# Two transformer layers with attention, recurrence and two expert stages: the first stage reordered, pad writes moved, last sums on one engine

## The chip, the cores and the metric

The kernel runs on one core of one Trainium2 chip. The metric is the device time of one execution in microseconds (us); lower is better. TensorE (PE), VectorE (DVE), ScalarE (ACT), GpSimd (POOL) and the DMA queue engine (SP) run one program each and wait for one another by semaphores.

## What is computed

The input x is [2, 1024, 128], float32: two batches of 1024 tokens, 16 tiles of 128 tokens in all. The reference, cut to its four stages (`conv3_over_tokens` stands for its three shifted products):

```python
x = x + attention(layernorm(x), w_qkv, w_proj, b_proj, w_dwc, b_dwc)
x = x + experts0(layernorm(x), router_w, w1, w2)
x = x + recurrence(layernorm(x), Wa, Wx, ba, bx, Lam)
x = x + experts1(layernorm(x), router_scale, router_w, gating_w, linear_w, per_expert_scale)

# attention, 16 heads of 8
q, k = norm(relu(q) + eps), norm(relu(k) + eps); q, k = norm(q**3), norm(k**3)
kv  = einsum('bhnd,bhne->bhde', k, v)
z   = 1 / (einsum('bhnd,bhd->bhn', q, k.sum(axis=2)) + eps)
out = einsum('bhnd,bhde,bhn->bhne', q, kv, z)
out = out + conv3_over_tokens(out) + b_dwc
return out @ w_proj.T + b_proj
# experts: 8 experts, the best 2 of each token, weighted by their softmax
```

`kv` and `z` sum over all tokens of a batch, so no output of a batch can be had before all its keys.

## The kernel before

Everything is float32. The attention works in groups of four tiles (g = 0 to 3; groups 0 and 1 are batch 0), and each engine's order is written out by hand. For a group: DVE takes statistics (`stats_in0`), ACT the square root (`deviation`), DVE the reciprocal (`scale`), DVE (groups 0 and 1, `norm`) or ACT (groups 2 and 3, `norm_late`) the normalised rows XN; TensorE turns them (`turn`, L730), ACT copies them to XNT (`turned`); TensorE makes keys (`project_k`, L740), values (`project_v`, L753) and queries (`project_q`, L747); ACT takes relu and square (`squares_k`, `squares_q`), DVE the cube and the head sums (`keys`, `queries`), TensorE the sum `kv_sum` (L774). After both groups of a batch DVE makes KVX (`kv_block`, L1233); then in three pieces of 3, 3 and 2 tiles: `attend` (L787), `attended` (L1242, L1245), `turn_out` (L794), a copy on ACT, and `output` (L804), the product with w_proj and the convolution in one, whose result DVE adds to X (`projected`), with the statistics of the next norm.

The router of layer 0 isn't a product on the finished rows: its logits are a part from the old rows (`old_logits`, L764, eight products a batch) plus a part that comes out of `output`. `setup_sums` (L710 to L712) and `setup_bias` (L718 to L720) make, once, the column sums and bias rows that these need. `spin` (L703) issues products of ones that nothing reads.

For each batch of eight tiles DVE then picks the best two experts (`dve_route`), TensorE counts ranks (`pe_rank`, L641 to L650), DVE makes slot numbers (`dve_slots`, L999 to L1002) and weights (`dve_weights`, L1017 to L1030), ACT makes the normalised rows PBF (`row_norm`) and their second copy (`act_second`), and POOL scatters the 16 row blocks to DRAM (`pool_scatter`, L301). When both batches are counted, DVE makes the table of 39 slot tiles (`dve_table`; row numbers at L1085).

The expert stages go through these 39 tiles. SP (`sp_ffn`) loads a tile (L228) after reading its row from the table (L225), and writes a block of pad rows behind the region of each expert (L235). Tiles 0 to 8 hold rows of batch 0 alone and are loaded early (EARLY is 9); tile 9 and later wait for the second batch's scatters and for all eight pads:

```python
            for j in range(EARLY):
                load(j)
                if j < EXPERTS:
                    ...
                    sp.dma_start(slots_d[l][bass.ds(row, P), :], PAD[:, :]).then_inc(s[f"pads_{l}"], 16)
            sp.wait_ge(s[f"scat1_{l}"], 16 * BT * TOP)
            sp.wait_ge(s[f"pads_{l}"], 16 * EXPERTS)
```

For a tile TensorE turns the rows (`xpose`, L663), makes the up product (L670, 8 passes) and the down product of the tile before (L680, 8 passes in layer 0, 4 in layer 1); it issues `xpose(a + 1)` ahead of `up(a)`. A float32 product counts as two passes in the profile. POOL writes the results to DRAM (L309). At the end SP loads both results of each token (BQ, L247), DVE adds them to X (`dve_residual`, L1132 and L1136) with, for groups 1 and 3, the two results first added on POOL (`pool_sum`, L317), and SP stores (L276).

## Time and profile before

| | |
|---|---|
| three runs, us | 345.45 (median), 344.13, 345.76 |
| the profiled execution, us | 345.77 |
| its span, us | 343.9 |
| busy: PE, DVE, ACT, POOL | 269.8 (78%), 189.8 (55%), 134.8 (39%), 168.0 (49%) |
| PE busy with spins (L703) | 55.4 us, 392 passes |
| mean granted TensorE clock | 0.88 of full speed |
| DMA moved | 30.44 MB, mean 88 GB/s |

Busy times overlap, so their shares don't say what sets the end; the chain of waits does. The profile shows, for every stretch of idle time, who ended it ("<-"). The granted clock of TensorE is 1.00 (2.4 GHz) or 0.50 (1.2 GHz). "SPq", "ACTq" and the like are the DMA-issuing side of an engine. Stages by the trace: attention and routing of layer 0 until 82, its experts until 166, recurrence and routing of layer 1 until 249, its experts until 321, then the last sums and stores.

### The profile page before, as it was taken

To read this page: it belongs to the slowest core of one execution; us is meant where nothing else is said; L and a number is where in the kernel's file an instruction comes from. 1 tells how busy PE (TensorE), PEld (TensorE's weight loads), DVE (VectorE), ACT (ScalarE), POOL (GpSimd) and SP (SyncE) were. 2 spreads that over 40 slices of the span, in tenths; PEclk is the share of its full clock that TensorE was granted. 3 is DMA by queue.
4 is the path that set the end of the run, shared out by engine and by line. 5 is a ranking of instruction groups with operands and counts; after the bars stand their busy time and mean duration, and the time that the engine had idled before them with its cause. 6 is when DMAs were issued, how large, how long until landed. Compare 5 with 4: busy or idle time off the path is not lost.

```text
span 343.9 us, 7260 instructions
## 1 busy us (share of the span) xinstructions
PE 269.8 (78%) x1998; PEld 251.6 (73%) x1998; DVE 189.8 (55%) x660; ACT 134.8 (39%) x307; POOL 168.0 (49%) x194
## 2 busy tenths in 40 slices
PE   6889576920799999999996788789968799999200
PEld 6878565820789999999983557779958799999100
DVE  3488786667233444444139998875834265565040
ACT  2264780180234444444202853304114366666100
POOL 4000037706776545455324424288777776666320
PEclk9999878965699999999998896995898899999855
DMA  7999001101443332211080000011134343321291
GB/s 210 164 396 388 6 16 56 51 8 52 104 112 98 88 88 66 69 37 35 3 243 3 2 0 0 10 39 39 48 94 118 102 109 99 97 77 43 56 283 30
DMA packets 35977, 30.44 MB, mean 88 GB/s; under 512 B 5055, under 2 KB 32074, under 8 KB 35938
## 3 DMA queue, kind: packets, MB, share of 16 engines
q1 hardware_dynamic: 30672, 21.16, 22.3%
q0 software_dynamic: 4544, 8.47, 7.4%
q10 hardware_dynamic: 722, 0.34, 0.4%
q8 instruction: 18, 0.29, 0.4%
q14 instruction: 21, 0.17, 0.2%
HBM read 18.31 MB, written 12.55 MB: 90 GB/s over the span
## 4 chain that ended last, share of the span: by engine, by line
PE 44%; DVE 18%; issue 9%; SPq 9%; DMA 8%; POOL 5%; ACT 3%; POOLq 0%; ACTq 0%; DVEq 0%
PE bank L670 14%; PE bank L680 11%; DMA BQ<-expert_out 3%; PE bank L804 3%; PE bank L703 2%; POOL expert_out L309 2%; SPq L225 2%; PE bank L629 2%; SPq L234 2%; SPq L228 2%; PE bank L663 2%; SPq L235 2%; DMA expert_out<-YS,XS 2%; DMA XS<-slots 2%; POOL slots L301 2%
## 5 line engine op out<-in xcount | busy, mean ns | idle before, releaser
L301 POOL DMA_INDIRECT slots<-PBF,SL x64 | 65.6, 1025 | 81.7 <-issue 60.6
L309 POOL DMA_INDIRECT expert_out<-YS,XS x78 | 76.8, 985 | 47.8 <-DVE YS L1106 28.7
L670 PE MATMUL bank<-XT,WS 128*128 128x128 f32 x624 | 86.6, 284 | 0.0
L670 PEld LDWEIGHTS bank<-XT,WS 128*128 128x128 f32 x624 | 79.4, 199 | 0.6 <-DVE WS L1100 0.4
L680 PE MATMUL bank<-W,H 128*128 x468 | 66.4, 279 | 0.6 <-DVE H L1112 0.6
L680 PEld LDWEIGHTS bank<-W,H 128*128 128x128 f32 x468 | 60.0, 196 | 0.8 <-issue 0.8
L703 PE MATMUL bank<-ONES 128*128 128x128 f32 x392 | 55.4, 310 | 1.3 <-POOL NEGHALF L330 1.0
L703 PEld LDWEIGHTS bank<-ONES 128*128 128x128 f32 x392 | 53.7, 224 | 1.4 <-POOL NEGHALF L330 1.0
L1100 DVE COPY WS<-W 128x512 f32 x78 | 34.7, 444 | 34.9 <-issue 29.0
L403 ACT ACTIVATE XT<-bank 128x128 f32<-128x128 f32 x78 | 21.3, 273 | 42.9 <-PE bank L663 42.9
L663 PE MATMUL bank<-IDENT,XS 128*128 128x128 f32 x78 | 22.9, 294 | 18.7 <-DMA XS<-slots 18.6
L437 ACT ACTIVATE H<-bank 128x512 f32<-128x512 f32 x39 | 23.3, 597 | 26.1 <-PE bank L670 26.1
L1106 DVE TENSOR_SCALAR YS<-bank,XS 128x128 f32<-128x128 f32 x39 | 13.7, 351 | 31.2 <-PE bank L680 30.0
L1112 DVE TENSOR_TENSOR H<-bank,G 128x256 f32<-128x256 f32 x39 | 16.5, 424 | 20.5 <-PE bank L680 10.3
L663 PEld LDWEIGHTS bank<-IDENT,XS 128*128 128x128 f32 x78 | 11.5, 147 | 21.1 <-DMA XS<-slots 11.2
L441 ACT ACTIVATE G<-bank 128x256 f32<-128x256 f32 x39 | 14.9, 383 | 21.8 <-PE bank L670 21.4
L403 ACT ACTIVATE XNT<-bank 128x512 f32<-128x512 f32 x12 | 6.9, 592 | 38.0 <-PE bank L614 32.8
L284 POOL TENSOR_TENSOR RSTD<-VE,NEGHALF 128x4 f32<-128x4 f32 x8 | 8.6, 1080 | 15.2 <-DVE VE L918 15.2
L447 ACT ACTIVATE YS<-bank,XS 128x128 f32<-128x128 f32 x39 | 14.3, 367 | 4.4 <-PE bank L680 2.1
L317 POOL TENSOR_TENSOR BQ<-BQ 128x512 f32<-128x512 f32 x4 | 5.0, 1260 | 19.2 <-DMA BQ<-expert_out 19.2
L804 PEld LDWEIGHTS bank<-WKX,O 128*128 128x128 f32 x96 | 11.4, 190 | 0.5 <-issue 0.5
L1132 DVE TENSOR_TENSOR X<-X,BQ 128x512 f32<-128x512 f32 x4 | 2.7, 686 | 16.3 <-DMA BQ<-expert_out 16.3
(211 smaller groups left out, 343.7 us busy)
## 6 DMA issues: line engine op xcount, KB each, us to landing
W<-in_wpack SPq DMA_DIRECT2D x14, 512.0 KB, 10.9
XS<-slots SPq DMA_DIRECT2D x78, 65.0 KB, 1.9
BQ<-expert_out SPq DMA_DIRECT2D x16, 256.0 KB, 4.8
slots<-PAD SPq DMA_DIRECT2D x32, 65.0 KB, 4.3
expert_out<-YS,XS POOLq DMA_INDIRECT x78, 2.3
X<-in_x SPq DMA_DIRECT2D x4, 256.0 KB, 6.3
slots<-PBF,SL POOLq DMA_INDIRECT x64, 2.4
out<-X SPq DMA_DIRECT2D x4, 256.0 KB, 2.5
```

Of the source, the lines that this page charges most:

```text
L301: nc.gpsimd.indirect_dma_start(slots_d[l][:, :], bass.IndirectOffsetOnAxis(SL[:, l, t, k:k + 1], 0), PB[:, k, t, :], None, bounds_check=XR ...
L309: nc.gpsimd.indirect_dma_start(ys_d[l][:, :], bass.IndirectOffsetOnAxis(XS[a % NXS][:, CH:CH + 1].bitcast(i32), 0), YS[a % NYS][:, :], Non ...
L403: nc.scalar.activation(dst, src, ACT.Copy).then_inc(s[sm], 1)
L437: nc.scalar.activation(H[a % 2][:, :], bank[2 + a % 3][:, :], ACT.Gelu).then_inc(s["gel"], 1)
L441: nc.scalar.activation(G0[a % 2][:, :], bank[2 + a % 3][:, 0:HID1], ACT.Gelu_apprx_tanh).then_inc(s["gel"], 1)
L663: nc.tensor.transpose(bank[a % 2][:, 0:P], XS[a % NXS][:, 0:CH], IDENT[:, :]).then_inc(s["xt_ps"], 1)
L670: last = nc.tensor.matmul(bank[2 + a % 3][:, ks], WS[a % 2][:, ks], XT[a % 2][:, :], start=True, stop=True)
L680: last = nc.tensor.matmul(bank[5 + a % 2][:, 0:CH], H[a % 2][:, k * P:(k + 1) * P], down_w[:, bass.ds(e, 1), k, :], start=(k == 0), stop=( ...
L703: mm(free[:, 0:P], ONES[:, :], ONES[:, :], start=True, stop=True)
L804: last = mm(piece_bank[p][:, i * PX:(i + 1) * PX], O[:, b, at:at + P], WKX[:, k, :], start=(k == 0), stop=(k == 2))
L1100: V.tensor_copy(WS[a % 2][:, :].unsqueeze(1), up_w[:, bass.ds(e, 1), :]).then_inc(s["staged"], 1)
L1112: V.tensor_tensor(H[a % 2][:, 0:HID1], bank[2 + a % 3][:, HID1:2 * HID1], G0[a % 2][:, :], ALU.mult).then_inc(s["gated"], 1)
```

## The change

It makes these edits. In the start of the first stage TensorE runs 14 spins instead of 10, then the first turn, and the weight sums (`setup_sums`, `setup_bias`) come behind the products of the first groups; the six spins between them go. `output` of batch 0 comes ahead of `project_k(2)`. The old logits are made in two halves of four, between the turn_outs. 52 spins are added: 6 ahead of batch 0's rank sums, 5 and 5 among the products of batch 1's keys, 16 ahead of and 20 behind batch 1's rank sums. On ACT the work of group 2 and 3 moves behind the routing of batch 0. Of the eight rows of a batch to be normalised for the scatter, five stay on ACT and three go to DVE (`rows_rest`), and the weights are made ahead of the slots. The rank sums of batch 0 use another bank, so the attention of batch 1 waits until DVE has read them (`early`). In both expert stages the pads are written two by two behind the third load. TensorE takes the second transpose behind the first up product. At the very end DVE adds all eight results, POOL none. The diff, cut to its core:

```diff
-        rank_bank = [[bank[1], bank[2]], [bank[4], bank[5]]]
+        rank_bank = [[bank[5], bank[2]], [bank[4], bank[5]]]
...
-            for j in range(EARLY):
+            sp.wait_ge(s[f"padrow_{l}"], 1)
+            for j in range(3):
                 load(j)
...
+            for e in range(EXPERTS):
+                row = sp.value_load(CNTI[0:1, l, 0, e:e + 1], min_val=e * REG, max_val=e * REG + TOKENS)
+                sp.dma_start(slots_d[l][bass.ds(row, P), :], PAD[:, :]).then_inc(s[f"pads_{l}"], 16)
+                if e % 2 == 1:
+                    load(3 + e // 2)
+            for j in range(7, EARLY):
+                load(j)
...
             pool_ffn(pool, 1)
-            for g in range(1, GROUPS, 2):
-                pool_sum(pool, 1, g)
...
             deviation(0, 0, TG)
+            turned(0)
+            deviation(0, TG, 2 * TG)
+            squares_k(0)
+            turned(1)
+            squares_q(0)
             act.wait_ge(s["set1_ps"], 1)
             act_copy(act, SETUP[:, 0:17 + EXPERTS], bank[7][:, 0:17 + EXPERTS], "set1")
...
+            squares_k(1)
+            squares_q(1)
+            deviation(0, 2 * TG, 3 * TG)
...
             row_norm(0, 5)
             act_exps(act, 0, 0)
-            row_norm(5, BT)
             act_second(act, 0, 0)
+            squares_k(2)
+            turned(3)
+            squares_q(2)
             squares_k(3)
             squares_q(3)
...
-                if a + 1 < B + SLOT_TILES:
+                if a > B and a + 1 < B + SLOT_TILES:
                     xpose(a + 1)
                 up(a)
+                if a == B:
+                    xpose(a + 1)
...
-            if g % 2 == 0:
+            if l == 1 or g % 2 == 0:
                 v.wait_ge(s[f"yl{g}_{l}"], 16 * TOP)
...
+            def rows_rest(b):
+
+                first = b * BT + 5
+                v.wait_ge(s["x1a"], 3 * (b + 1))
+                v.wait_ge(s["rs1"], b + 1)
+                for t in range(first, (b + 1) * BT):
+                    ins = V.tensor_scalar(PB[:, 0, t, 0:CH], xrow(t), MV[:, 1, t, 0:1], RSTD[:, 1, t:t + 1],
+                                          ALU.subtract, ALU.mult)
+                ins.then_inc(s["rowd"], 1)
...
             keys(0)
-            scale(0, 2 * TG, 3 * TG, 3)
+            setup_columns()
             keys(1)
+            scale(0, 2 * TG, 3 * TG, 3)
             queries(0)
             queries(1)
...
             dve_route(v, 0, 1, chain)
+            rows_rest(1)
+            dve_weights(v, 0, 1, chain)
             dve_slots(v, 0, 1, chain)
-            dve_weights(v, 0, 1, chain)
             dve_table(v, 0, chain)
```

Three places of the order. First TensorE, at the start of the program, before (bank is the output in PSUM; ONES is the spins' operand, XN the rows to turn, VR and BQ the values and keys of a kv_sum):

```order
L703 MATMUL bank<-ONES 128x128 x10
L710 MATMUL bank<-RW,ONES 128x16
L711 MATMUL bank<-COLS,WP 128x1
L712 MATMUL bank<-ROWS,ONES 128x8
L703 MATMUL bank<-ONES 128x128 x4
L718 MATMUL bank<-IDENT,BT 128x128
L719 MATMUL bank<-RWC,BT 128x8
L720 MATMUL bank<-RWC,WP 128x8
L703 MATMUL bank<-ONES 128x128 x2
L730 MATMUL bank<-IDENT,XN 128x128 x4
L740 MATMUL bank<-WQKV,XNT 128x128 x4
```

and the same place in the changed kernel:

```order
L704 MATMUL bank<-ONES 128x128 x14
L731 MATMUL bank<-IDENT,XN 128x128 x4
L741 MATMUL bank<-WQKV,XNT 128x128 x4
L754 MATMUL bank<-WQKV,XNT 128x128 x4
L731 MATMUL bank<-IDENT,XN 128x128 x4
L748 MATMUL bank<-XNT,WQKV 128x512
L711 MATMUL bank<-RW,ONES 128x16
L712 MATMUL bank<-COLS,WP 128x1
L713 MATMUL bank<-ROWS,ONES 128x8
L741 MATMUL bank<-WQKV,XNT 128x128 x4
L776 MATMUL bank<-VR,BQ 128x144 x4
```

The first turn has moved ahead of all weight sums, and the second half of the sums (L719 to L721) stands further back, ahead of the second kv_sum.

Second, TensorE from the end of batch 0's output product on, before (M and MC are the selection and its running count, OTM the attended rows):

```order
L804 MATMUL bank<-WKX,O 128x136 x15
L753 MATMUL bank<-WQKV,XNT 128x128 x4
L730 MATMUL bank<-IDENT,XN 128x128 x4
L641 MATMUL bank<-M,NLOWER 128x64
L642 MATMUL bank<-MC,ONES 128x64
L648 MATMUL bank<-MC,ONES 128x8
L740 MATMUL bank<-WQKV,XNT 128x128 x4
L747 MATMUL bank<-XNT,WQKV 128x512
L774 MATMUL bank<-VR,BQ 128x144 x4
L753 MATMUL bank<-WQKV,XNT 128x128 x4
L774 MATMUL bank<-VR,BQ 128x144 x4
```

and now, from the ranks on:

```order
L704 MATMUL bank<-ONES 128x128 x6
L640 MATMUL bank<-M,NLOWER 128x64
L641 MATMUL bank<-MC,ONES 128x64
L647 MATMUL bank<-MC,ONES 128x8
L741 MATMUL bank<-WQKV,XNT 128x128 x4
L748 MATMUL bank<-XNT,WQKV 128x512
L704 MATMUL bank<-ONES 128x128 x5
L776 MATMUL bank<-VR,BQ 128x144 x4
L754 MATMUL bank<-WQKV,XNT 128x128 x4
L704 MATMUL bank<-ONES 128x128 x5
L776 MATMUL bank<-VR,BQ 128x144 x4
```

Six spins stand ahead of the rank sums and twice five between the products of batch 1's keys; the other products keep their order here.

Third, ACT from the exponents of batch 0's routing on, before (PBF are the rows to scatter, BQ and SQ queries or keys and their squares, O the turned attention rows):

```order
L421 ACTIVATE EX<-EX 128x64
L510 ACTIVATE PBF<-X,NB,RSTD 128x128 x3
L403 ACTIVATE PBF<-PBF 128x8x128
L481 ACTIVATE BQ<-bank 128x512
L485 ACTIVATE SQ<-BQ,EPSC 128x512
L489 ACTIVATE BQ<-bank 128x512
L493 ACTIVATE SQ<-BQ,EPSC 128x512
```

and now:

```order
L423 ACTIVATE EX<-EX 128x64
L404 ACTIVATE PBF<-PBF 128x8x128
L483 ACTIVATE BQ<-bank 128x512
L487 ACTIVATE SQ<-BQ,EPSC 128x512
L404 ACTIVATE XNT<-bank 128x512
L491 ACTIVATE BQ<-bank 128x512
L495 ACTIVATE SQ<-BQ,EPSC 128x512
L483 ACTIVATE BQ<-bank 128x512
L487 ACTIVATE SQ<-BQ,EPSC 128x512
```

The keys of group 2, the copy of the turned group 3 and the queries of group 2 have come behind the second copy (PBF<-PBF); three row norms are gone from ACT.

## Rows read from the trace of the kernel before

**Rows 1.** Timeline, 0 to 25 us; columns: start us, us, engine, line, operation, [idle before <-releaser].
```profile
5.60 0.38 DVE L1161 BATCH_NORM_AGGREGATE MV<-ST 128x2 f32<-128x6 f32 x4
...
6.63 1.11 DVE L1178 TENSOR_SCALAR XN<-X,MV,RSTD 128x128 f32<-128x128 f32 x4
...
12.74 0.86 DVE L1159 BATCH_NORM_STATS2 ST<-X 128x6 f32<-128x128 f32 x4
...
14.26 0.60 ACT L403 ACTIVATE XNT<-bank 128x512 f32<-128x512 f32 x1 [2.87 <-PE bank L730]
...
17.55 0.69 DVE L1211 SCALAR_TENSOR_TENSOR BQ<-BQ,SQ 128x512 f32<-128x512 f32 x1 [3.54 <-ACT SQ L485]
...
20.42 1.22 PE L774 MATMUL bank<-VR,BQ 128*128 128x144 f32 x8 [1.12 <-DVE VR L1224]
...
22.37 1.02 PE L747 MATMUL bank<-XNT,WQKV 128*128 128x512 f32 x2
...
23.23 1.85 PE L764 MATMUL bank<-RWC,XNT 128*128 128x8 f32 x16
...
24.06 0.72 ACT L493 ACTIVATE SQ<-BQ,EPSC 128x512 f32<-128x512 f32 x1
```

**Rows 2.** Timeline, 25 to 50 us: end of batch 0, its route, the next keys.
```profile
26.20 0.29 DVE L1233 TENSOR_TENSOR KVX<-bank,HEADM 128x128 f32<-128x128 f32 x1 [0.30 <-PE bank L774]
...
39.10 0.25 DVE L1161 BATCH_NORM_AGGREGATE MV<-ST 128x2 f32<-128x6 f32 x2
...
43.39 0.69 PE L641 MATMUL bank<-M,NLOWER 128*128 128x64 f32 x2 [4.26 <-DVE MC L969]
...
44.70 2.05 PE L740 MATMUL bank<-WQKV,XNT 128*128 128x128 f32 x8
...
46.54 1.78 PE L747 MATMUL bank<-XNT,WQKV 128*128 128x512 f32 x2
```

**Rows 3.** Timeline, 49.5 to 70 us: batch 1.
```profile
55.18 0.29 DVE L1233 TENSOR_TENSOR KVX<-bank,HEADM 128x128 f32<-128x128 f32 x1 [0.87 <-PE bank L774]
...
55.61 3.53 PE L787 MATMUL bank<-KVX,BQ 128*128 128x144 f32 x16 [0.47 <-DVE KVX L1235]
...
62.49 5.81 PE L804 MATMUL bank<-WKX,O 128*128 128x136 f32 x48
...
69.60 0.25 DVE L1161 BATCH_NORM_AGGREGATE MV<-ST 128x2 f32<-128x6 f32 x2
```

**Rows 4.** Timeline, 70 to 108 us: routing of batch 1, table, first expert tiles.
```profile
75.96 0.22 DVE L999 TENSOR_TENSOR SP<-bank,EBASE 128x64 f32<-128x64 f32 x1 [2.02 <-PE bank L650]
...
77.89 0.19 DVE L1030 TENSOR_TENSOR PBF<-PR 128x16 f32<-128x16 f32 x1
...
83.48 0.36 SPq L228 DMA_DIRECT2D XS<-slots  x1
```

**Rows 5.** Chain, 99 to 106 us, in order of time: start us, us, what.
```profile
100.91 2.87 DMA slots<-PAD
...
104.58 1.88 DMA XS<-slots
```

**Rows 6.** Chain, 0 to 160 us: two tiles of layer 0 at full clock.
```profile
106.83 0.90 PE bank L670 x8
...
108.73 0.89 PE bank L670 x8
```

**Rows 7.** Timeline, 240 to 262 us: layer 1's first load.
```profile
249.89 0.36 SPq L228 DMA_DIRECT2D XS<-slots  x1
```

**Rows 8.** Timeline, 258 to 276 us: expert tile 7 of layer 1.
```profile
268.97 0.33 PE L663 MATMUL bank<-IDENT,XS 128*128 128x128 f32 x1 [2.01 <-DMA XS<-slots]
```

**Rows 9.** Chain, 256 to 344 us: tiles 9 and 10 of layer 1 transposed.
```profile
273.73 0.11 PE bank L663
...
275.18 0.11 PE bank L663
```

**Rows 10.** Timeline, 318 to 344 us: the last sums.
```profile
334.68 0.69 DVE L1136 TENSOR_TENSOR X<-X,BQ 128x512 f32<-128x512 f32 x1 [1.42 <-POOL BQ L317]
```

More of the change, by code:

```diff
@@ L534, in _ @@
                 attention_out(0, p)
-            squares_k(2)
             deviation(0, 3 * TG, TILES)
-            squares_q(2)
             norm_late(3)
-            turned(3)
             deviation(1, 0, BT)
@@ L755, in project_v, with old_logits @@
                 last.then_inc(s["v"], 1)
-            def old_logits(b):
-                if b == 0:
+            def old_logits(b, first, end):
+                if b == 0 and first == 0:
                     pe.wait_ge(s["bcols"], 2)
                     pe.wait_ge(s["xnT"], 2)
-                for t in range(BT):
+                for t in range(first, end):
                     g = b * BG + t // TG
@@ L830, in _ @@
             turn_out(0, 0)
+            old_logits(0, 0, 4)
             turn_out(0, 1)
+            old_logits(0, 4, BT)
+            turn_out(0, 2)
+            for p in range(3):
+                output(0, p)
             project_k(2)
-            turn_out(0, 2)
-            output(0, 0)
-            project_q(2)
-            output(0, 1)
-            output(0, 2)
             project_v(2)
             turn(3)
+            project_q(2)
+            pe.wait_ge(s["x1a"], 1)
+            spin(6, bank[6])
             pe_rank(pe, 0, 0)
@@ L1286, in _ @@
             scale(0, 3 * TG, TILES, 4)
-            for p in range(3):
-                projected(0, p)
+            projected(0, 0)
+            biased(2)
+            projected(0, 1)
+            projected(0, 2)
             scale(1, 0, BT, 1)
@@ L1305, in _ @@
             kv_block(1)
+            biased(3)
             for p in range(3):
                 attended(1, p)
[L1308 to L1309 removed]
             old_part(1)
```

65 lines of the change are left out of this document (28 added, 37 removed).

## The prediction

> **What bounds the kernel now.** I read the chain of waits first, for which engine ends each stage, then the timelines of the stages the change touches, then the chain over the first expert tiles, and last the timeline of the end. The profiled execution took 345.77 us (span 343.9); the sum below is made against it. The median of the runs, 345.45, lies 0.3 under it. Less than 0.5% (1.7 us) is what a measurement of this kernel can't tell from no change.
>
> The reader is to see four places. (1) At the start the first transposed group is copied to XNT only at 14.26, although its norm ends at 7.74 [rows 1]: TensorE does the weight sums first, which wait for a DMA and for ACT and DVE in turn. (2) Batch 0 is done at 39.35 and batch 1 at 69.85 (the last aggregates [rows 2, 3]); between, TensorE waits 4.26 us for the routing and comes back at half clock (project_k, eight passes, takes 2.05 us, project_q 1.78 [rows 2]; the 48 passes of the output product take 5.81, 0.12 each, at full clock [rows 3]), and the attention of batch 1 is again at half clock (3.53 us for 16 passes [rows 3]). (3) From the table on, SP issues loads and pad writes in turn: first load at 83.48, last pad at 100.91, 15 places at 1.16 us, and tile 9 waits for that pad to land (2.87) and then for its own load (issued 104.58, 1.88) [rows 4, 5]. (4) At the end DVE waits 1.42 us for POOL's sum [rows 10].
>
> **The change part by part.** Times are of the changed kernel on the clock of this trace.
>
> *Weight sums behind the first turn, fourteen spins.* Norm 0 ends at 7.74 as before; the turn follows at about 8. Group 1 then binds: statistics 0.86 + 0.38, 0.65 to the norm (from 5.98, where the aggregates of group 0 end, to 6.63), norm 1.11, so 10.9; statistics of group 2 to 12.1 [rows 1]. keys(0) takes 2.75 (from 17.55 until just before kv_sum starts at 20.42 [rows 1]): 14.9. The column setup, three operations of about 0.2 like the short ones of [rows 4]: 15.4. keys(1): 18.2. Here a new wait appears: the square root of group 2 now stands behind squares_q(1) on ACT, and TensorE reaches that product 3.0 us after kv_sum(0) starts (20.42 to 23.39 [rows 1]), at 17.9; relu and square add 1.4 (to 24.78, where L493 ends [rows 1]), the root 0.3: 19.6. Scale 0.4 and two queries of 0.7: 21.3. kv_sum(1) no longer has the 1.85 us of old logits ahead of it [rows 1] and is done by 19.7. So KVX of batch 0 starts at 21.3, not 26.20 [rows 2]: **4.9 gained**.
>
> *Output product ahead of batch 1's keys, half logits.* The four-and-four logits lie in TensorE's waits for DVE between the turn_outs; some 0.4 of their 1.85 sticks. In batch 1, DVE's chain through attended with TensorE's turn_outs gives an output start 7.3 after KVX (55.18 to 62.49 [rows 3]); without the 1.1 of half clock (below) and with 0.4 instead of 1.1 of logits it is 5.5, so 26.8. The end follows the output's start by 7.36 (62.49 to 69.85 [rows 3]), DVE's three pieces; biased(2), an addition of 0.7 like the one of [rows 10], is put among them and adds 0.2 beyond its waits: 34.4, not 39.35. The 4.9 stays, nothing is added, as the work taken out of TensorE's way was not what DVE waited for.
>
> *Routing and the keys behind it.* Without turned(3) ahead of the root ACT is free 0.25 earlier; the selection is ready at 38.2, the exponents' input at 38.5. rows_rest adds three norms of 0.28 on DVE (1.11 for four [rows 1]): 39.4. On ACT the second copy takes about 1.0 from there (an estimate: 1,024 columns where XNT's 512 take 0.60 [rows 1]), squares_k(2), moved behind it, 1.4, turned(3) 0.6: 42.4. Only then can TensorE start project_k(3), against 44.70 [rows 2]: of 4.9 only 2.3 is left on this engine. TensorE has nothing from the rank sums (done 38.9) to 42.4. In the trace the same hole in front of the same products let the clock fall. So I take it that project_k(3) starts at half clock in spite of the six spins, and that the ten spins moved behind it are then work in its way. project_k, project_q, ten spins, kv_sum(2), project_v: 52 passes by 0.12 is 6.2 us at full clock, kv_sum(3) at 48.6. At half clock for 4.7 us (43.39 to about 48 in the trace, project_q's end being 48.32 [rows 2]) 2.3 is lost: 50.9, plus kv_sum 1.2: KVX of batch 1 at 52.1, against 55.18 [rows 3]: 3.1. The ends of that cost are 1.5 and 3.2, so KVX at 51.3 to 53.0.
>
> *Attention of batch 1.* With spins right ahead I expect full clock: 16 passes of a little over 0.12 are 2.2 instead of 3.53 [rows 3], of which DVE's chain passes on 1.1. Output starts 5.5 after KVX, and the rest keeps its 7.36. Batch 1 ends at 65.0 against 69.85. A half-clock stretch may also fall on TensorE's two-microsecond hole ahead of turn(2); for that I take 0.3 off: **4.6 gained**, bounds 3.3 and 5.7.
>
> *Weights before slots, warm rank.* DVE idles 2.02 ahead of the slots now [rows 4]. The slots take 0.8 from 75.96, so the weights 1.3, to 78.08, where L1030 ends [rows 4]. rows_rest, 0.84, and these 1.3 fill the wait and 0.1 more; what follows comes 1.3 early, less the overrun and hand-overs: **1.1 gained** for table and scatters alike. The sixteen spins buy nothing more, as DVE is later than the rank sums.
>
> *Pads later, both layers.* The issue count is the same, 17 ahead of tile 9. Tile 6's load moves from place 12 to 14, the last pad from 15 to 13, so it lands before load 9 is due. But tiles 3, 4 and 5 come 3.5 us apart and TensorE needs 1.9 per tile of layer 0 [rows 6]; it stands until load 6, place 14: 83.48 + 14 by 1.16 + 1.9 = 101.6, then three tiles of 1.9: tile 9 is transposed at 107.3, against 106.5 now (104.58 + 1.88 [rows 5]). What the earlier pad saves, the late load 6 takes. Places at 1.11 us, as in layer 1, would make it 106.6. With a chance that half clock (2.05 for eight passes [rows 2]) slows part of those three tiles, by up to 1.7: **0.9 lost**, bounds 0.1 and 2.5. Layer 1, same count from its first load at 249.89 [rows 7]: load 6 lands at 267.4, three tiles of 1.45 (273.73 to 275.18 [rows 9]): 271.8 against 273.73, if the clock is full. But here TensorE has 1.45 of work in each 3.3 us, and behind the 2.01 stall before tile 7 [rows 8] it fell to half (tiles 7 and 8 take 4.76 to tile 9, where two at full clock take 2.90), so I take it fallen: 1.7 to 3.4 lost, **0 net**, bounds 1.9 gained and 1.5 lost.
>
> *Transpose behind the first up.* Tile 0's product starts 2 us earlier; the wait for load 6 covers it: 0.
>
> *Last sums on DVE.* DVE's wait of 1.42 for POOL's sum goes, but for some 0.1 of it the data isn't there, and one more DVE addition of 0.69 takes its place [rows 10]: **0.6 gained**. Group 1's falls inside waits for data.
>
> Sum: -4.6 - 1.1 + 0.9 + 0 - 0.6 = -5.4. 345.77 - 5.4 = 340.4; with the runs' median a little under the profiled one, **340.2**.
>
> **The rivals.**
> (a) *The expert stage starts clean.* Places at 1.11, full clock on tiles 6 to 9 of both layers: 0.8 and 1.9 more, **337.5**. For: in the trace full clock survived TensorE's short stalls of layer 0. Against: the stalls now are three times as long. 0.15.
> (b) *The batch 1 keys eat the gain.* Half clock through all 52 passes and the attention: 0.9 more there, 1.1 for the attention, 0.5 for output: **342.7**. For: it is what the trace did. Against: ten spins. 0.12.
> (c) *The start doesn't do what it says.* If TensorE is not at full clock by 8 us, the first turn, keys and values are slow as before; DVE's chain through group 1 hides some, 2 of 4.9 goes: **342.4**. 0.06.
> (d) *Slower: half clock from tile 3 on.* At half clock a tile of layer 0 takes 3.8, more than the 3.5 between loads, so TensorE never stands and never catches up; if the clock doesn't come back before tile 9, six tiles from 91 make it 113.7, 7.2 late; in layer 1 four tiles by 2.9 from 267.4 end 2.5 late. 9.7 against 6.3 gained: **349**. It decides once some five tiles of layer 0 run slow. For: TensorE waits before each of them. Against: an engine busy throughout came back to full clock in every stage of this trace (after 43.39 by 49, [rows 2]). 0.05.
>
> Rival (d) is also what a section of the Trainium skill describes: "TensorE: Matmul & The Clock Gate", "HAM oscillation", has a kernel whose products between two DMA waits are short, and every one of its tiles starts throttled. By that rule the time is (d)'s or near it; by this trace's layer 0, where tiles waiting for loads still ran at full clock, it is the forecast's.
>
> **How the numbers follow.** Forecast 0.62, (a) 0.15, (b) 0.12, (c) 0.06, (d) 0.05. The forecast's own bounds, ends of the unknown costs not all at once, are 338.2 to 342.2. The range takes in (a), (b) and (c): 336.8 to 343.2. Faster by over 0.5% means under 343.7: all but (d) and the upper edge of (b) and (c), 0.89; within 0.5%: 0.06; slower: 0.05.
>
> **What would show it.** XNT's first copy near 8; KVX at 21.3 and about 52; last aggregates near 34.4 and 65; DVE's scale(2) waiting for ACT near 18 to 19.5; project_k(3) near 2 us for its eight passes; slots after weights; pads' wait gone at tile 9 but TensorE waiting for loads 4, 5 and 6; no POOL row in the last 20 us. The prediction is wrong if batch 1's KVX comes later than 53.5, or if tile 9 of layer 0 comes more than 3 us later behind the first load than the 23 us it takes now.

## The result and the profile after

The changed kernel takes **332.0 us**, median of 4 runs (330.22 to 332.9), against 345.34 for the kernel before on the same chip: ratio 0.9595, 95% interval 0.9544 to 0.9646. The forecast was 340.2, range 336.8 to 343.2: right in direction, less than half the gain. The profiled execution took 331.88 us (before 345.77), its span is 330.1 (343.9), so there are 13.8 us to find. Two later groups of runs give the same kernel 330.8 and 331.2, ratios 0.9582 and 0.9615. Some executions run slower at a lower granted clock; the ratios leave them out, which matters most in run 2, where two of its four executions, the profiled one among them, are of that kind.

Both traces read at the same marks, in order of time:

| mark | before | after | gained so far | forecast so far |
|---|---|---|---|---|
| batch 0's last aggregate ends | 39.35 | 34.65 | 4.7 | 4.9 |
| batch 1's last aggregate ends | 69.85 | 63.85 | 6.0 | 4.6 |
| first load of layer 0 | 83.48 | 76.21 | 7.3 | 5.7 |
| layer 0, tile 9 transposed | 106.50 | 100.70 | 5.8 | 4.8 |
| POOL's last scatter of layer 0 | 167.83 | 161.97 | 5.9 | 4.8 |
| first load of its results | 171.32 | 164.15 | 7.2 | 4.8 |
| first load of layer 1 | 249.89 | 241.53 | 8.4 | 4.8 |
| POOL's last scatter of layer 1 | 321.76 | 314.41 | 7.4 | 4.8 |
| last output issued | 335.39 | 327.43 | 8.0 | 5.4 |
| end of the span | 343.9 | 330.1 | 13.8 | 5.4 |

The last line is the surprise: 5.8 of the 13.8 us come after the last instruction that computes anything. The timeline of the end of the changed kernel (answers to [rows 10]):

```profile
314.41 0.97 POOL L312 DMA_INDIRECT expert_out<-YS,XS  x1 [0.33 <-issue]
316.57 4.99 SPq L250 DMA_DIRECT2D BQ<-expert_out  x8
325.99 0.69 DVE L1143 TENSOR_TENSOR X<-X,BQ 128x512 f32<-128x512 f32 x1 [0.19 <-DMA BQ<-expert_out]
326.72 0.69 DVE L1147 TENSOR_TENSOR X<-X,BQ 128x512 f32<-128x512 f32 x1
```

The last residual ends at 327.41, 2.7 us ahead of the span's end, and the last output takes 2.3 to land. Before, the last residual ended at 335.37 [rows 10] and the span at 343.9. What lies there is told by each engine's closing instructions, which nobody wrote: the profile books them under line 75, `with ctx:`, the block that holds the program. Before:

```profile
L75 POOLq DRAIN  x1: 10370/10370/10370, 333.3 to 333.3; - x1
L75 SPq COMPARE_BRANCH  x1: 41/41/41, 337.7 to 337.7; - x1
L75 SPq EVENT_SEMAPHORE  x1: 17/17/17, 343.9 to 343.9; - x1
```

After:

```profile
L75 POOLq DRAIN  x1: 10250/10250/10250, 314.2 to 314.2; - x1
L75 SPq COMPARE_BRANCH  x1: 41/41/41, 329.8 to 329.8; - x1
L75 SPq EVENT_SEMAPHORE  x1: 17/17/17, 330.1 to 330.1; - x1
```

(Durations in ns, then first and last start.) SP's branch is where it has seen the output land. Before, it stood at 337.7 and the closing semaphore at 343.9: POOL's closing instruction, a DRAIN, had begun with POOL's last sum at 333.35 and took 10.37 us, to 343.7. In the changed kernel POOL's last instruction is the scatter at 314.41, the drain is over at 324.4, and the end follows the output by 0.4.

The start, on DVE and TensorE of the changed kernel (answers to [rows 1 to 3]; rows of ACT, DVE and PE put together in order of time):

```profile
8.16 0.60 ACT L404 ACTIVATE XNT<-bank 128x512 f32<-128x512 f32 x1 [1.85 <-PE bank L731]
20.18 0.18 DVE L1182 RECIPROCAL RSTD<-SD 128x4 f32<-128x4 f32 x1 [1.40 <-ACT SD L474]
21.68 0.28 DVE L1244 TENSOR_TENSOR KVX<-bank,HEADM 128x128 f32<-128x128 f32 x1
34.40 0.25 DVE L1172 BATCH_NORM_AGGREGATE MV<-ST 128x2 f32<-128x6 f32 x2
42.44 2.08 PE L741 MATMUL bank<-WQKV,XNT 128*128 128x128 f32 x8 [3.18 <-ACT XNT L404]
48.05 1.05 PE L754 MATMUL bank<-WQKV,XNT 128*128 128x128 f32 x8
51.30 0.29 DVE L1244 TENSOR_TENSOR KVX<-bank,HEADM 128x128 f32<-128x128 f32 x1 [0.81 <-PE bank L776]
51.73 2.23 PE L791 MATMUL bank<-KVX,BQ 128*128 128x144 f32 x16 [0.47 <-DVE KVX L1246]
63.60 0.25 DVE L1172 BATCH_NORM_AGGREGATE MV<-ST 128x2 f32<-128x6 f32 x2
```

They show XNT's copy at 8.16 instead of 14.26, the new wait for the square root ahead of 20.18, project_k(3) at half clock (2.08 us for eight passes), project_v at full clock (1.05) and the attention at full clock (2.23 for its 16 passes, 3.53 before). Then the routing, where DVE's wait ahead of the slots is gone [rows 4], and SP's queue with TensorE's waits (answers to [rows 4, 5]):

```profile
69.78 0.19 DVE L1040 TENSOR_TENSOR PBF<-PR 128x16 f32<-128x16 f32 x1
69.87 0.22 DVE L1009 TENSOR_TENSOR SP<-bank,EBASE 128x64 f32<-128x64 f32 x1
```

```profile
76.21 2.57 SPq L228 DMA_DIRECT2D XS<-slots  x3
79.55 1.48 SPq L234 DMA_DIRECT2D slots<-PAD  x2
81.86 0.36 SPq L228 DMA_DIRECT2D XS<-slots  x1
92.73 17.53 SPq L228 DMA_DIRECT2D XS<-slots  x16
```

```profile
87.61 0.33 PE L662 MATMUL bank<-IDENT,XS 128*128 128x128 f32 x1 [1.19 <-DMA XS<-slots]
91.48 0.33 PE L662 MATMUL bank<-IDENT,XS 128*128 128x128 f32 x1 [1.74 <-DMA XS<-slots]
94.95 0.33 PE L662 MATMUL bank<-IDENT,XS 128*128 128x128 f32 x1 [1.35 <-DMA XS<-slots]
```

Load 6 is issued at place 14, 16.5 us behind the first (1.18 a place), and TensorE waits before tiles 4, 5 and 6, as forecast.

### The profile page after: what moved, and what is told of

Its sections match the earlier page's. It is cut to its first block, busy times and chain, and to the rows that moved or that the text cites. A ratio compares the mean times of both kernels' runs of the same rounds, so it can differ in the third digit from the quotient of the medians.

```text
span 330.1 us, 7467 instructions
## 1 busy us (share of the span) xinstructions
PE 273.6 (83%) x2098; PEld 256.5 (78%) x2098; DVE 192.5 (58%) x668; ACT 132.6 (40%) x301; POOL 165.8 (50%) x192
## 3 DMA queue, kind: packets, MB, share of 16 engines
HBM read 18.31 MB, written 12.55 MB: 93 GB/s over the span
## 4 chain that ended last, share of the span: by engine, by line
PE 48%; DVE 17%; SPq 10%; DMA 9%; issue 8%; ACT 5%; POOL 3%; POOLq 0%; DVEq 0%; ACTq 0%
PE bank L669 19%; PE bank L679 14%; DMA BQ<-expert_out 3%; PE bank L808 2%; PE bank L662 2%; SPq L233 2%; DMA X<-in_x 2%; SPq L234 2%; SPq L225 2%; PE bank L629 2%; POOL slots L304 2%; SPq L228 2%; SPq L250 2%; DVE I L971 1%; DMA XS<-slots 1%
## 5 line engine op out<-in xcount | busy, mean ns | idle before, releaser
L304 POOL DMA_INDIRECT slots<-PBF,SL x64 | 66.5, 1039 | 73.9 <-DVE SL L1012 55.9
L669 PE MATMUL bank<-XT,WS 128*128 128x128 f32 x624 | 85.6, 282 | 1.2 <-ACT XT L404 0.9
L669 PEld LDWEIGHTS bank<-XT,WS 128*128 128x128 f32 x624 | 78.3, 197 | 2.0 <-DVE WS L1111 1.1
L704 PE MATMUL bank<-ONES 128*128 128x128 f32 x492 | 67.3, 304 | 1.0 <-POOL NEGHALF L333 1.0
L704 PEld LDWEIGHTS bank<-ONES 128*128 128x128 f32 x492 | 66.1, 219 | 2.5 <-issue 1.4
L662 PE MATMUL bank<-IDENT,XS 128*128 128x128 f32 x78 | 22.4, 287 | 15.1 <-DMA XS<-slots 15.1
L439 ACT ACTIVATE H<-bank 128x512 f32<-128x512 f32 x39 | 23.3, 597 | 24.8 <-PE bank L669 24.8
L1123 DVE TENSOR_TENSOR H<-bank,G 128x256 f32<-128x256 f32 x39 | 16.6, 424 | 21.5 <-PE bank L679 11.4
L1143 DVE TENSOR_TENSOR X<-X,BQ 128x512 f32<-128x512 f32 x6 | 4.1, 691 | 16.4 <-DMA BQ<-expert_out 16.4
L808 PE MATMUL bank<-WKX,O 128*128 128x136 f32 x96 | 11.4, 279 | 0.0
```

What stands on the lines that cost most here:

```text
L304: nc.gpsimd.indirect_dma_start(slots_d[l][:, :], bass.IndirectOffsetOnAxis(SL[:, l, t, k:k + 1], 0), PB[:, k, t, :], None, bounds_check=XR ...
L439: nc.scalar.activation(H[a % 2][:, :], bank[2 + a % 3][:, :], ACT.Gelu).then_inc(s["gel"], 1)
L662: nc.tensor.transpose(bank[a % 2][:, 0:P], XS[a % NXS][:, 0:CH], IDENT[:, :]).then_inc(s["xt_ps"], 1)
L669: last = nc.tensor.matmul(bank[2 + a % 3][:, ks], WS[a % 2][:, ks], XT[a % 2][:, :], start=True, stop=True)
L704: mm(free[:, 0:P], ONES[:, :], ONES[:, :], start=True, stop=True)
L808: last = mm(piece_bank[p][:, i * PX:(i + 1) * PX], O[:, b, at:at + P], WKX[:, k, :], start=(k == 0), stop=(k == 2))
```

## Experiments

Each run was forecast by rival theories, named by letters in the text ahead of its result. All ratios are to the kernel before on the same chip, with 95% intervals; the changed kernel's is 0.9595, 0.9582 and 0.9615 in three groups. "Gap" below is the time from POOL's last scatter of layer 0 to the first load of its results.

**1. The two last sums back on POOL.** In the changed kernel:

```diff
+            for g in range(1, GROUPS, 2):
+                pool_sum(pool, 1, g)
```

with dve_residual as before for layer 1.

> The changed kernel with its last two sums (groups 1 and 3 of layer 1) given back to POOL; all else as changed. Theory D (POOL's closing drain): in both traces POOL's last program instruction is followed by a DRAIN of some 10.3 us (from 333.35 before, from 314.18 in the changed kernel), and the end waits for it. Here the last sum would start when group 3 has landed, at about 326.0, the drain ends at 336.4 and the program 0.1 later: +6.2, 338.2 us, and some 6 us without any DMA at the end. Theory S (the sums are worth what they take on DVE's chain, as predicted): +0.6, 332.6 us.

Measured 336.62 (4 runs), ratio 0.9783 (0.9709 to 0.9856). The sum starts at 323.83 and this is the rest of its trace:

```profile
323.83 1.26 POOL L320 TENSOR_TENSOR BQ<-BQ 128x512 f32<-128x512 f32 x1 [2.04 <-DMA BQ<-expert_out]
325.12 0.69 DVE L1149 TENSOR_TENSOR X<-X,BQ 128x512 f32<-128x512 f32 x1 [1.28 <-POOL BQ L320]
```

```profile
L75 POOLq DRAIN  x1: 10370/10370/10370, 323.8 to 323.8; - x1
L75 SPq COMPARE_BRANCH  x1: 41/41/41, 328.2 to 328.2; - x1
L75 SPq EVENT_SEMAPHORE  x1: 17/17/17, 334.3 to 334.3; - x1
```

The output is there at 328.2 and the program waits 6.1 us more, for the drain from 323.8 to 334.2. Theory D holds (338.2 us, a ratio of 0.979); S expected 332.6, 0.963, which lies outside the interval.

**2. The kernel before, only the two sums moved to DVE.**

```diff
-            for g in range(1, GROUPS, 2):
-                pool_sum(pool, 1, g)
```

and dve_residual as in the change.

> The kernel before with nothing changed but the last two sums of layer 1 on DVE. Theory D: the drain starts with POOL's last scatter (321.76 before) and is over at 332, so the end follows the last output's landing (about 337.1): 6.3 less than 345.4, 339.0 us. Theory S: 344.8 us.

The four runs took 335.84 to 342.36, with 340.93 as their median; the ratio, 0.9805 (0.9691 to 0.9919), rests on two of them, 335.84 and 340.12. So this one edit is worth 2% of the kernel, within 0.8 and 3.1%. The two lie 3 us under and 1 over D's 339.0, and S's 344.8 is outside the interval. In the trace, which is of the run of 341.74, the tail is 0.4 us instead of 6.2:

```profile
L75 POOLq DRAIN  x1: 10250/10250/10250, 323.6 to 323.6; - x1
L75 SPq COMPARE_BRANCH  x1: 41/41/41, 339.5 to 339.5; - x1
L75 SPq EVENT_SEMAPHORE  x1: 17/17/17, 339.9 to 339.9; - x1
```

**3. One tiny instruction late on POOL.** In the changed kernel, behind its last scatter:

```diff
+            pool.wait_ge(s["res_1"], GROUPS)
+            g_.memset(NEGHALF[:, 0:1], -0.5)
```

> The changed kernel with one more instruction on POOL, behind its last scatter: it waits for the last residual and writes one column that nobody reads afterwards. Nothing waits for it. Theory D: it starts at 327.5, the drain lasts until 337.8, the end comes 7.8 to 8 us later: 340.0 us. Theory S: nothing waits for it, 332.0 us. A third (D2): only a real sum on POOL, with its operands of 512 columns, brings the long drain: then 332.0 here, but 338 in the run with POOL's sums.

Measured 337.21 (2 runs), ratio 0.9782 (0.9695 to 0.987), for a memset of 0.1 us that nobody waits for:

```profile
325.98 0.10 POOL L402 MEMSET NEGHALF<- 128x1 f32 x1 [12.18 <-DVE X L1149]
```

```profile
L75 POOLq DRAIN  x1: 9173/9173/9173, 326.0 to 326.0; - x1
L75 SPq COMPARE_BRANCH  x1: 41/41/41, 328.3 to 328.3; - x1
L75 SPq EVENT_SEMAPHORE  x1: 17/17/17, 335.3 to 335.3; - x1
```

The end comes 7.0 us behind the output, so D2 is wrong and S too; D's 340.0 is 2.8 over the median. The DRAIN starts up to 0.5 us ahead of POOL's last instruction and so takes in its time; that is why its length differs. Its end doesn't: in all 17 traces of this study it comes 9.06 to 9.07 us behind the end of POOL's last instruction, be that a scatter (12 traces), a sum (4) or a memset (1). What POOL does in that time the traces don't show.

**4. SP's old order of pads**, both layers, in the changed kernel (the removed and added lines of sp_ffn in the diff, turned round).

> The changed kernel with SP's old order in both layers (one pad behind each load). Theory P (the later pads cost TensorE a wait for loads 3 to 6): tile 9 of layer 0 came 24.9 us behind the first load instead of 23.5, layer 1's 25.0 instead of 24.2 (copies to XT), so the old order gives 1.4 and 0.8 back: 329.8 us. Rival N (the order is neutral, as the number of issues ahead of tile 9 is the same and the difference is the start's clock): 332.0 us. Rival C (in this kernel's clock the old order's waits let TensorE fall to half clock more often): 333 us or more.

Measured 329.45 (5 runs), ratio 0.9558 (0.9491 to 0.9625). In layer 0 tile 9 is copied to SBUF, 0.3 us behind the start of its transpose, 23.4 us behind the first load (24.8 in the change), the same 23.4 as before: that is theory P. Layer 1 gave nothing back (24.9 against 25.0). The intervals overlap; what is shown is the 1.4 us in the trace, and that C is wrong.

**5. The changed kernel again.**

> The changed kernel once more, on the chip of this group of runs, as the measure for the three beside it: a ratio to the kernel before of 0.9595, as first measured, so some 331 to 332 us. Its trace also says which stretches differ from run to run: if the gap of 24.8 us from layer 0's first load to tile 9, of 2.2 us from the last scatter to the first load of its results, and of 75.9 us from there to layer 1's table repeat within 0.5, they belong to the program and not to the one run.

Measured 330.8 (4 runs), 0.9582 (0.9522 to 0.9642). First load to tile 9 is 25.0, gap 2.3, results to layer 1's table 76.4. A third trace, from the last group, has 24.6, 2.2 and 79.4: the first two belong to the program; the last wanders by some us. It goes with TensorE's clock: in the 17 traces the granted clock is 0.50 for 17.1, 20.5 or 23.9 us of this stretch, and the stretch is 75.0 to 76.5 us long in the eleven with 17.1, 76.0 to 77.8 in the four with 20.5, 77.6 and 79.4 in the two with 23.9.

**6. Slots ahead of the weights again.** For both batches:

```diff
-            dve_weights(v, 0, b, chain)
             dve_slots(v, 0, b, chain)
+            dve_weights(v, 0, b, chain)
```

> The changed kernel with the slots ahead of the weights again, in both batches of layer 0; rows_rest stays ahead of both. Theory W (the prediction: DVE waits for the rank sums where it could do the weights): the weights' 1.3 us no longer lie in a wait, so table and scatters come 1.1 to 1.3 later behind batch 1's aggregates than now (63.95 to 74.95 is 11.0 now), first load 12.4 behind them instead of 12.3... 13.5, and the time is 1.1 more than the changed kernel's. Rival V: rows_rest, which stays, already fills the wait and the rank sums are the bound no more; then nothing, or under 0.4.

Measured 331.54, ratio 0.9596 (0.9542 to 0.965). From the last aggregate to the table it takes 11.4 instead of 11.1 us (12.4 before the change), so rival V holds. The trace shows why; the sixteen spins stand ahead of these rank sums:

```profile
68.95 0.37 PE L649 MATMUL bank<-MC,ONES 128*128 128x8 f32 x2
69.35 0.23 DVE L1009 TENSOR_TENSOR SP<-bank,EBASE 128x64 f32<-128x64 f32 x1 [0.25 <-PE bank L649]
```

The rank sums run at full clock, take 1.3 us instead of 2.3 (73.62 to 75.92 before), and DVE's wait for them is 0.25, not 2.02 [rows 4].

**7. No spins around batch 1's rank sums.**

```diff
-            pe.wait_ge(s["x1a"], 4)
-            spin(16, bank[6])
             pe_rank(pe, 0, 1)
-            spin(20, bank[6])
```

> The changed kernel without the 16 spins ahead of batch 1's rank sums and the 20 behind them. Theory N (the prediction: those spins buy nothing that ends a wait): the stretch from first load to tile 9 stays at 24.8, the time within 0.5 of the changed kernel's. Theory K (they keep TensorE's clock for the first expert tiles): tiles 0 to 2 run at half clock, since TensorE then did nothing for 10 us before them; as loads 3 to 6 come 3.5 us apart, up to 1.7 us of it reaches tile 9: +0.5 to +1.7. Theory H (rival d of the prediction): half clock stays from tile 3 on, +7.

Measured 331.52, ratio 0.9615 (0.9516 to 0.9714); 11.2 us from aggregate to table, 24.9 from first load to tile 9. Theory N holds for the time. K's half clock did come (the granted clock is 0.50 from 66.8 to 83.9 us, where the change has it from 69.8 to 73.2 and from 80.0 to 83.4), but none of it reached tile 9. With run 6 it says more than either: the rank sums at full clock and the weights in the wait are two covers for the same 1.2 us, and one of them is enough. rows_rest (0.86 us on DVE) also stands in that wait in both runs, and no run takes away all of them; in run 13, without rows_rest and with the slots first, spins alone bring the 12.4 to 11.4.

**8. Early pads.** Both layers: four pads as soon as their rows are known, before the wait for the table, then this order:

```diff
+            sp.wait_ge(s[f"padrow_{l}"], 1)
+            for e in range(4):
+                pad(e)
+            sp.wait_ge(s[f"rows_{l}"], 1)
+            sp.wait_ge(s[f"scat0_{l}"], 16 * BT * TOP)
+            for f, i in [('L', 0), ('L', 1), ('L', 2), ('L', 3), ('P', 4), ('L', 4), ('P', 5), ('L', 5), ('P', 6), ('L', 6), ('P', 7), ('L', 7), ('L', 8)]:
+                (load if f == "L" else pad)(i)
```

> The changed kernel with SP's expert start rewritten in both layers: four pads go out as soon as their rows are known (before the table is), then four loads, then a pad ahead of each load up to load 7, load 8; the wait for pads and scatters stays ahead of load 9. Theory P (SP's places between first load and load 9 are the bound, 17 at 1.16 us; now there are 13): load 9 is then bound by the last scatter's landing, about 93.8 in layer 0 and 261.5 in layer 1, tile 9 copied at about 96.0 and 263.8 where the changed kernel has 101.0 and 266.5: -5.0 and -2.7, 324.3 us. Rival Q (four pads take 4.6 us from the pad rows' time and push the first load back, as SP has less than that until the table is ready): first load up to 2 us later in each layer, 327 us. Rival R (the loads are bound by something else than places, so nothing comes of it): 332.

Measured 329.43 (4 runs), ratio 0.9541 (0.9496 to 0.9586). Tile 9 of layer 0 is copied at 97.8 (101.0), 21.0 us behind the first load: 3.2 us earlier of the 5.0 expected. The first load itself comes 0.4 later behind the last aggregate (12.75 us, not 12.36), a small part of what Q feared. In layer 1 tile 9 is 22.4 behind, and TensorE waits 4 us for load 9, which waits for POOL's last scatter (SP waits 5.0 us for it, and 2.3 in layer 0). So R is wrong for the trace: places were the bound in layer 0; behind them come the scatters. The time is another matter: P expected 324.3, and 0.9541 can't be told from the change's 0.9582 by their intervals.

**9. No spins between the batches.**

```diff
-            pe.wait_ge(s["x1a"], 1)
-            spin(6, bank[6])
...
-            spin(5, bank[6])
             kv_sum(2)
             project_v(3)
-            spin(5, bank[6])
```

> The changed kernel without the sixteen spins between the batches (six ahead of batch 0's rank sums, five and five between the keys and kv_sums of batch 1). Theory W (the prediction: project_k(3) starts at half clock in spite of the six, and the ten are work in its way): KVX of batch 1 comes about 1.2 us earlier behind that of batch 0 than the 29.5 us it takes now, with half clock in the same place, and the last aggregate with it: 330.6 us or a little less. Theory K (they hold the clock): without them TensorE falls to half clock again between kv_sum and the attention, the 16 passes of the attention take 3.5 instead of 2.2 us, and batch 1's last aggregate, 29.2 us behind batch 0's now, comes 1 us or more later: 333 us.

Measured 329.95, ratio 0.9562 (0.9468 to 0.9656). KVX of batch 1 comes 29.6 us behind that of batch 0, as in the first trace of the change. K is wrong, as the attention is at full clock. W isn't seen in this trace: without spins kv_sum(2) stands at half clock,

```profile
45.07 2.13 PE L776 MATMUL bank<-VR,BQ 128*128 128x144 f32 x8
49.05 1.22 PE L776 MATMUL bank<-VR,BQ 128*128 128x144 f32 x8 [0.94 <-DVE VR L1231]
50.73 2.23 PE L791 MATMUL bank<-KVX,BQ 128*128 128x144 f32 x16 [0.47 <-DVE KVX L1242]
```

with them it takes 1.15; what the spins gain in clock they take in place, and the second kv_sum waits for DVE anyway. But this distance is 29.4 to 30.9 us in the eleven traces with these spins and the same start, and 29.6 and 28.8 in the two without (this one and run 15's), so a gain of up to 1 us by leaving them out is not excluded.

**10. Weight sums ahead of the first turn**, in the changed kernel, on all three engines as before.

> The changed kernel with the weight sums, their column setup and their copy ahead of the first turn again (ten spins, sums, four spins, bias, two spins, as before), everything else as changed. Theory A (the prediction's first term): XNT's first copy goes from 8.2 back to about 14, KVX of batch 0 from 21.2 to 26, and as nothing behind it has slack, batch 0's and batch 1's last aggregates and the table move by the same 4.5 to 5 us: 336.7 us. Rival B (part is absorbed by the hole between the batches, where TensorE waits for the routing, or by x's loads): batch 0 moves by 4.8, batch 1 by less than 3.5: 335 us or less.

Measured 335.42, ratio 0.969 (0.9599 to 0.9782). The marks: XNT 14.3, KVX of batch 0 at 27.5, batch 1's last aggregate at 70.3, where the change's three traces have 62.8 to 64.2. By the marks theory A holds and B doesn't: batch 1 moves by 6.1 to 7.5 us, more than A's 5. By the times they can't be told apart: 335.42 is B's 335 as well as A's 336.7, and the ratio makes the move 0.9% or 3.2 us, with intervals that overlap the change's. The trace is of the slowest of the four runs.

**11. Pads early, then one behind each load.**

```diff
+            for f, i in [('L', 0), ('P', 4), ('L', 1), ('P', 5), ('L', 2), ('P', 6), ('L', 3), ('P', 7), ('L', 4), ('L', 5), ('L', 6), ('L', 7), ('L', 8)]:
+                (load if f == "L" else pad)(i)
```

> As the run with early pads (four pads ahead of the table), but behind it the old order: one pad behind each of loads 0 to 3, then loads 4 to 8 in a row. All pads are out by place 8. Theory P (what counts is that no load from 3 on waits longer than TensorE's tile): loads 1 to 4 come 2.3 apart and cost TensorE some 1.2 us against its 1.9 per tile in layer 0, but no later load is late and the pads have landed long before load 9; tile 9 within 20 to 21.5 us of the first load in layer 0 (21.0 with the other order), 22.4 or less in layer 1, where the last scatter's landing sets load 9: 329 us, the same as the other within its uncertainty. Rival T (tile 9 in both layers is set by the scatters' landing and by the clock TensorE has when it comes): same to within 0.5 whatever the order.

Measured 329.84, ratio 0.9547 (0.9448 to 0.9646). Tile 9 of layer 0 comes 23.1 us behind the first load, 2.1 more than in run 8, layer 1's 22.4 as there. P's 20 to 21.5 is missed: in this order loads 1 to 3 of layer 0 came 2.3 to 2.9 us apart and TensorE's granted clock was 0.50 from 77.5 to 87.8 (to 84.3 in run 8), over tiles 0 to 2; from tile 4 on it waited for nothing, and so the delay reached tile 9. Pads first is better in layer 0; in layer 1 it makes no difference, as T said. The times, 329.84 and 329.43, are the same within their intervals.

**12. The kernel before with memsets on POOL.**

```diff
+            for i in range(48):
+                g_.memset(SCR[:, i:i + 1], 0.0)
```

> The kernel before with 48 one-column memsets on POOL while it waits at the start (into a tile of their own), which nobody reads; nothing else. They move the places at which POOL's instructions are fetched. Theory F: before, the last scatter of layer 0 took 3.5 us (twice in two traces) until its results could be loaded, where the changed kernel and all its variants show 2.2, because a 16 KB instruction fetch lay on a DMA engine from 169.1 to 170.2, on the last rows' way; with the fetch moved 1 to 2 us earlier it takes 2.2: -1.3, 343.9 us if the median of before is 345.3. Rival G: it is something else of this stretch (the order of the stages, the waits): 3.5 as before, 345.3.

Measured 343.37 (10 runs), ratio 0.9926 (0.9882 to 0.9971), but the gap is still 3.5 and the fetch still 1.4 us behind the scatter. The edit did not do what it was for, so it decides nothing, except that the fetch is hardly POOL's. The 0.7% it gained has no cause that I can show: its trace gains 1.5 us between layer 0's results and layer 1's first load and 1.3 from there to tile 9.

**13. The kernel before with 20 spins ahead of batch 1's rank sums.**

```diff
+            pe.wait_ge(s["x1a"], 4)
+            spin(20, bank[6])
             pe_rank(pe, 0, 1)
```

> The kernel before with 20 spins on TensorE ahead of batch 1's rank sums (it waits 5.3 us there), nothing else. In all traces so far the gap from POOL's last scatter of layer 0 to the first load of its results is 3.5 to 3.8 us in the three with a 16 KB instruction fetch 1.3 to 1.4 us behind that scatter's start (before, before with DVE's sums, before with POOL's memsets), and 2.2 to 2.4 in the ten without. POOL's memsets did not move that fetch, so it is not POOL's. Theory F2 (it is TensorE's own code, and it lies in the way of the last rows): 20 spins more put it earlier, out of the last scatter's landing, and the gap is 2.2 to 2.4: -1.3 there. Rival G: the fetch stays away and the gap is 3.5 all the same, or the fetch does not move. The rank sums at full clock give 0.5 to 0.7 more at the table.

Measured 341.8 (10 runs), ratio 0.9923 (0.9885 to 0.9961). The gap is 2.2 and the fetch is gone from it. Transfers by queue (packets, MB, share of 16 engines), of the kernel before from 168 to 171.5 us, then of this run from 169.3 to 172.8, both around the last scatter's landing:

```profile
q8 instruction: 1, 0.02, 1.9%
q0 software_dynamic: 64, 0.00, 1.4%
```

```profile
q1 hardware_dynamic: 66, 0.03, 3.7%
q0 software_dynamic: 64, 0.00, 1.4%
```

Timeline of the kernel before, and of this run:

```profile
167.83 0.98 POOL L309 DMA_INDIRECT expert_out<-YS,XS  x1 [0.30 <-issue]
171.32 0.38 SPq L247 DMA_DIRECT2D BQ<-expert_out  x1
```

```profile
169.20 0.98 POOL L309 DMA_INDIRECT expert_out<-YS,XS  x1 [0.30 <-issue]
171.41 0.38 SPq L247 DMA_DIRECT2D BQ<-expert_out  x1
```

In this run the 16 KB fetch starts 1.0 us ahead of the last scatter; before, it started 1.3 behind it. Over all 17 traces, both layers: three gaps with that fetch 1.3 to 1.4 us behind the scatter take 3.5, 3.5 and 3.8 us, all others 2.2 to 2.4. F2 holds. As the ratio equals run 12's, the total does not confirm the 1.3; the gap does.

**14 and 15. The change again, and a version with early pads and no spins between the batches** (the edits of runs 8 and 9 together).

> The changed kernel as the measure for the next one on the same chip: ratio 0.958 to 0.960.

> The changed kernel with the early pads (four ahead of the table, four between loads 4 and 8) and without the sixteen spins between the batches: the two edits of which one alone gave a ratio of 0.9541 and the other 0.9562. Theory P (the earlier tile 9 of layer 0 is kept to the end: 101.0 to 97.8 in the traces): 2 to 3 us less than the changed kernel, 328.5 us against 331, of which the spins are nothing. Rival T (the stages behind wait for the clock or the scatters anyway, and what is gained ahead is lost by the end): within 0.5 us of the changed kernel.

The change: 331.2 (6 runs), 0.9615 (0.955 to 0.968). The version: **325.09** (6 runs, 324.81 to 325.66), ratio **0.9448** (0.9397 to 0.9499), 6 us less than the change, and the best here. SP's queue in layer 0:

```profile
70.50 3.79 SPq L229 DMA_DIRECT2D slots<-PAD  x4
75.23 4.27 SPq L225 DMA_DIRECT2D XS<-slots  x4
88.15 21.18 SPq L225 DMA_DIRECT2D XS<-slots  x17
```

Four pads lie in the time in which SP waited for the table. Tile 9 is copied at 95.8, 20.6 behind the first load. P holds in kind, but it is 6 us and not 2 to 3, and either edit alone was worth about 0.4%. The trace places most of it: tile 9 of layer 0 comes 5.2 us earlier than in the change's first trace (101.0), of which 1.4 is there at batch 1's last aggregate (62.5) and the rest is the shorter way from the first load to tile 9, less 0.4 by which that load is late. All of that is kept to POOL's last scatter of layer 0, as tile 9 is 61.0 us ahead of it in every trace. Behind it the trace gains another 2 us, in stretches that wander between executions. Why all six runs keep it, within 1 us, isn't explained.

## Why the prediction was wrong

**Last sums on DVE: forecast 0.6, true 6.4.** This is the step that failed, and the cause is shown. "DVE's wait of 1.42 for POOL's sum goes" is right and worth 0.6 (8.0 against 7.4 in the table of marks); the other 5.8 is the end's wait for POOL's DRAIN. What the step left out is what POOL does after its last instruction. The sum was made up to the last residual, and the 8.5 us from there (335.37) to the end of the span (343.9) were taken as fixed, though an output issued at 335.39 is seen at 337.7. Runs 1 to 3 show it from both sides: putting the sums back costs 1.7 to 2.0% (0.9783 against 0.9582 to 0.9615), moving them alone gains 2.0%, and with a 0.1 us memset in their place the end is again 7.0 behind the output. The row was there to be read in the trace of before: DRAIN, 10,370 ns, at 333.3. With 5.8 for it the same working gives 334.4, 2.4 over the median; the terms below make up that rest.

**Start: forecast 4.9, true 4.5** at KVX of batch 0 (21.68 against 21.3, the square root's wait ending at 20.18 and not at 19.6). In run 10's trace it is passed on whole at least to layer 0's results (170.41, 6.3 us later than in the change); by its time that is not shown.

**Output ahead, half logits: forecast 34.4, true 34.65.**

**Keys of batch 1: forecast 52.1, true 51.30** (three traces: 50.3 to 51.6). project_k(3) at 42.4 and at half clock were as said; but TensorE had its full clock from 45.9 on, 3.5 us behind that start where the sum took 4.7. "The ten spins are work in its way" is half of it at most: in run 9's trace they are paid back in clock, while in run 15's, without them, KVX comes 0.6 us sooner behind batch 0's than in any trace with them. From there to the last aggregate it took 12.55 us, where 12.9 was forecast. Together batch 1 gains 6.0 instead of 4.6.

**Weights ahead of slots: forecast 1.1, true 1.3**, but the attribution was wrong. "The sixteen spins buy nothing more" holds only because the weights cover the wait too; runs 6 and 7 show that each of the two does it without the other, with rows_rest in the wait in both.

**Pads later: forecast 0.9 and 0, true 1.5 and 0.9 lost.** Load 6 at place 14 and the three waits came as worked out; a place took 1.18, not 1.16, and load 6 needed 2.2 to TensorE, not 1.9. Layer 1's 0.9 lies inside what its own traces differ by (23.3 to 25.0 in the change's three). Run 4's trace gives layer 0's 1.4 back. The half clock that the step foresaw for layer 1 came: in the changed kernel it is granted from 257.5 to 264.3, over tiles 6 and 7, where the second of them takes 2.5 us to the next (262.11 to 264.62).

**Not in the prediction at all: 1.3 at the landing of layer 0's last scatter** (run 13), and 1.2 between there and layer 1's first load. The latter isn't the change's: results to table took 77.6 in the trace of before, but 76.4, 76.1 and 75.0 in the traces of runs 2, 12 and 13 with the same code there; run 5 shows that it goes with the granted clock.

**Rivals.** None named the drain, so the range had no room for it. (a) was nearest by its number, but by luck: tiles 6 to 9 of layer 0 did run clean, yet at 1.18 a place and not 1.11, and in layer 1 the clock fell. (b) and (c) are wrong: the attention of batch 1 ran at full clock, and the first turn's copy came at 8.16. Their sums have slips: (c)'s 2 us lost make 342.2, not 342.4, and (d)'s 2.5 for layer 1 fits three tiles of 2.9 and not the four it names. (d) is wrong for layer 0: the windows of the changed kernel's expert start, two in layer 0 and two in layer 1 (columns: stretch, length, then busy time of PE, PEld, DVE, ACT and POOL, then the clock),

```profile
80.00:83.40 3.40, 3.07 (x16) 2.86 (x15) 0.63 (x1) 1.64 (x4) 2.53 (x3) 0.50 0.41 116
83.40:94.00 10.60, 6.98 (x56) 6.22 (x55) 2.69 (x7) 2.62 (x6) 8.12 (x9) 1.00 0.38 103
243.70:257.50 13.80, 7.80 (x60) 6.86 (x61) 4.18 (x9) 4.19 (x13) 10.74 (x11) 1.00 0.45 116
257.50:264.30 6.80, 5.78 (x29) 5.48 (x28) 1.70 (x4) 1.98 (x7) 4.99 (x6) 0.50 0.34 88
```

show TensorE at 0.5 for tiles 1 and 2 of layer 0 and at full clock from 83.4, while it waits 0.3 to 1.7 us before each of tiles 3 to 6. In layer 1, where it waited 0.7 to 2.1 us before each of tiles 2 to 6, it was at full clock up to 257.5 and then at 0.5 until 264.3. By the rule of the Trainium skill ("TensorE: Matmul & The Clock Gate", "HAM oscillation") every one of those tiles would have started throttled. The measurement decides: tiles 3 to 9 of layer 0 did not, and in layer 1 tiles 6 and 7 did and those on either side did not.

**What would show it:** all signs came but one, "no POOL row in the last 20 us": POOL's last row is 15.7 us ahead of the end, because the end was earlier than thought.

## What to carry to other kernels

Before summing a change, account for the span from its last useful instruction to its end: if an output is seen to land well before the span is over, look for the instruction that holds the end, here among the closing rows of each engine. Let POOL's last instruction end early: in all traces here its DRAIN was over 9.1 us behind it, and the program could not end sooner. Two sums of 1.3 us moved off its end were worth more than any other part of this change. When two edits cover the same wait, test each without the other before either is credited.
